# Rotary tables of later layers scaled in three pieces in place of two halves: a one-chip transformer block on eight cores

## The chip, the cores and the metric

The kernel runs on the 8 cores of one Trainium2 chip, the same program on each, with other data. Each core has TensorE (PE, matrix multiplication), VectorE (DVE), ScalarE (ACT), GpSimd (POOL) and SyncE (SP, which issues transfers). Engines run their own instruction lists in order and wait for one another by semaphores. The metric is the device time of the slowest core, in microseconds (us).

## What is computed

One block on a sequence of 2048 tokens of 128 features: a first attention by a running sum of quaternion products, and then a network of six layers with local attention and a gated feed-forward part. The change touches the rotary tables of the six layers:

```python
for i in range(DEPTH):                         # 6 layers
    x = attn_layer(shift_tokens(x), Wqkv[i], q_scale[i], k_scale[i], Wo[i]) + x
    x = ffn_layer(shift_tokens(x), ln_g[i], ln_b[i], W1[i], b1[i], W2[i], b2[i]) + x

# in attn_layer, 16 heads of 64, windows of 32 tokens:
q = l2norm(q) * qs
k = l2norm(k) * ksc
q = q * cos * scale + rotate_half(q) * sin * scale
k = k * cos * inv + rotate_half(k) * sin * inv
```

The factors qs and ksc of a layer are multiplied into the tables (cos and sin, with the scale by position), and the division by the norm is done behind the rotation.

## The kernel before

Each core takes 512 tokens (4 tiles of 128) whose last part it owns. Layers are counted from 0. Layers 0 and 1 run over tiles t = 0 to 3, layers 2 to 5 over t = 1 to 3 only, as the first tile is by then no longer needed: 20 tiles in all, numbered g (`TILES`, `FIRST_TILE`, `LAST_TILE`, `INDEX`).

Each engine has one loop over g, in which the steps of neighbouring tiles are written out in a fixed order, so that up to three tiles are in work at once. What the change touches is POOL's loop (from L459 on). In its turn g it does:

1. `table_half(g + 4)`: if tile g + 4 is tile number j of a layer L (`SPLIT_STEP`) and j is 0 or 1, `tables(L, j)` (L367) multiplies half of that layer's rotary table, two tiles of 256 columns, by the layer's factors, into one of two buffers `tabl`;
2. `add_halves(g + 1, 0, 1)` (L378), one of the four additions of 128x512 that put a rotated q or k together into u;
3. `ffn_inv_deviation(g - 1)` (L398, frs) and `ffn_diagonal(g - 1)` (L403, fdiag), on which the feed-forward part of an earlier tile waits;
4. `fold_squares(g + 1)` (L386), the first step of the sums of squares of q and k;
5. the other two additions for k (L378), and `unit(g + 1, 0)` and `unit(g + 1, 1)` (L393), which multiply u by rn, the inverse norms that VectorE has made from the folded squares;
6. `weights(g + 4)`: for j = 0 to 2, the low part of a third of the layer's projection weights (wlo, L361);
7. `add_halves(g + 2, 0, 0)` (L378).

So the table of one turn stands directly behind the wlo and the first addition of the turn before it. VectorE's `rotate` (L1310) multiplies the projections by `tabl`, and waits by `tabs_ready` (L1306) for the half that holds its tile; the tables wait by `rotated` until the layer two before has been rotated, as they reuse its buffer. VectorE's chain to rn is `square_sums` (L1317), `guard_sums` (L1323) and eight Newton steps (L1083 to L1090), with steps of other tiles between them; the steps on the last tile of a layer have one more instruction for the edge of the sequence (L1377). VectorE makes fvar (L1392), for which frs waits.

Of the kernel before, what the change touches and what calls it, by code (L numbers as in the profile page):

```python
# [17 lines left out]
ALU = mybir.AluOpType  # L18
# [4 lines left out]
SEQ, D, P = 2048, 128, 128  # L23
N = 512
NT = N // P
LAYERS, H, DH, W = 6, 16, 64, 32
# [18 lines left out]
INDEX = {lt: g for g, lt in enumerate(TILES)}  # L45
FIRST_TILE = [min(g for g, (l, t) in enumerate(TILES) if l == L) for L in range(LAYERS)]
LAST_TILE = [max(g for g, (l, t) in enumerate(TILES) if l == L) for L in range(LAYERS)]
OUT_TILES = NT - 1
PARTS = 3

SPLIT_STEP = {FIRST_TILE[L] + j: (L, j) for L in range(1, LAYERS) for j in range(PARTS)}
EDGE = N - FIRST
# [39 lines left out]
def program(nc, x_d, cst_d, qm_d, row_d, c_d, wmod_d, wkv_d, woa_d, tab_d, scl_d, wqkv_d, wo_d, w1_d, w2_d, prm_d,  # L92
            out_d):
    ctx = ExitStack()
    with ctx:
        def sb(name, shape, dt=F32):
            return ctx.enter_context(nc.sbuf_tensor(name, shape, dt))

        def sem(name):
            return ctx.enter_context(nc.semaphore(name))  # L100

        def after(engine, semaphore, count):

            if count > 0:
                engine.wait_ge(semaphore, count)
# [12 lines left out]
        xa = sb("xa", [P, 2 + N])  # L118
        xend = sb("xend", [P, OUT_TILES, P])
        wraw = sb("wraw", [P, 3 * INNER])  # L120
# [7 lines left out]
        scl = sb("scl", [P, LAYERS, 4 * DH])  # L128
        tab = sb("tab", [P, NT, 4 * DH])
        tabl = [sb(f"tabl{i}", [P, NT, 4 * DH]) for i in range(2)]  # L130
# [21 lines left out]
        fvar, frs, exponent, guard = (sb(n, [P, 1]) for n in ("fvar", "frs", "exponent", "guard"))  # L152
        yout = sb("yout", [P, OUT_TILES, D])

# [34 lines left out]
        in_tab, in_scl, in_prm, in_w1_early, zero_row = sem("in_tab"), sem("in_scl"), sem("in_prm"), sem("in_w1_early"), sem("zero_row")  # L189
        in_wqkv = [sem(f"in_wqkv{j}") for j in range(PARTS)]  # L190
        in_wo, in_w1, in_w2 = ([sem(f"{n}{i}") for i in range(2)] for n in ("in_wo", "in_w1", "in_w2"))
# [12 lines left out]
        w_high, w_low, tabs_ready, cleared, frames_cleared, masks_ready = (sem(n) for n in ("w_high", "w_low", "tabs_ready", "cleared", "frames_cleared", "masks_ready"))  # L204
# [3 lines left out]
        squared, rotated, added, sq_summed, ss_guarded, link, folded, inv_ready = (  # L208
            sem(n) for n in ("squared", "rotated", "added", "sq_summed", "ss_guarded", "link", "folded", "inv_ready"))
# [26 lines left out]
        def live(g):  # L236

            return 0 <= g < G

        def needs(g):  # L240

            L, t = TILES[g]
            return INDEX[(L - 1, t)] + 1 if L else 0
# [24 lines left out]
        def _(sp):  # L268
# [10 lines left out]
            sp.dma_start(woa, woa_d).then_inc(in_woa, 16)  # L279
            for j in range(PARTS):  # L280
                sp.dma_start(part(wraw, j), part(wqkv_d[0:P, :], j)).then_inc(in_wqkv[j], 16)
# [5 lines left out]
            def load_rest(L):  # L287
                i, rows = L % 2, slice(L * P, L * P + P)
                sp.dma_start(wo[i][:, :, :], wo_d[rows, :].rearrange("p (k d) -> p k d", d=D)).then_inc(in_wo[i], 16)
                sp.dma_start(w1[i][:, :], w1_d[rows, :]).then_inc(in_w1[i], 16)  # L290
                sp.dma_start(w2[i][:, :, :], w2_d[rows, :].rearrange("p (k d) -> p k d", d=D)).then_inc(in_w2[i], 16)

            def load_wqkv(L, j):

                sp.wait_ge(w_low, PARTS * (L - 1) + j + 1)
                sp.dma_start(part(wraw, j), part(wqkv_d[L * P:L * P + P, :], j)).then_inc(in_wqkv[j], 16)
# [24 lines left out]
            for L in range(2, LAYERS):  # L321
                sp.dma_start(w1_early[L], w1_d[L * P:L * P + P, :]).then_inc(in_w1_early, 16)
            for j in range(PARTS):
                load_wqkv(1, j)
            for g in range(G):
# [5 lines left out]
                if g == FIRST_TILE[L] + 1 and 0 < L < LAYERS - 1:  # L331

                    sp.wait_ge(f_x, 2 * (LAST_TILE[L - 1] + 1))
                    load_rest(L + 1)
            for j in range(OUT_TILES):
                sp.wait_ge(y_ready, j + 1)
                sp.dma_start(out_d[j * P:j * P + P, :], yout[:, j, :]).then_inc(out_done, 16)
            sp.wait_ge(out_done, 16 * OUT_TILES)
            sp.wait_ge(v_frames, 64 * G)

        @block.gpsimd
        def _(pool):
# [15 lines left out]
            def weights_low(L, j):  # L358

                pool.wait_ge(w_high, PARTS * L + j + 1)  # L360
                pool.tensor_tensor(part(wlo[L % 2], j), part(wraw, j), part(whi[L % 2], j), ALU.subtract).then_inc(w_low, 1)  # L361

            def tables(L, h):

                after(pool, rotated, 4 * (LAST_TILE[L - 2] + 1) if L > 1 else 0)
                r = slice(2 * h, 2 * h + 2)
                pool.tensor_tensor(tabl[L % 2][:, r, :], tab[:, r, :], scl[:, L:L + 1, :].broadcast_to([P, 2, 4 * DH]), ALU.mult).then_inc(tabs_ready, 1)  # L367

            def add_halves(g, j, x):

# [75 lines left out]
            for h in range(2):  # L446
                tables(0, h)
# [5 lines left out]
                    weights_low(*SPLIT_STEP[g])  # L453

            def table_half(g):
                if g in SPLIT_STEP and SPLIT_STEP[g][1] < 2:
                    tables(*SPLIT_STEP[g])

            for g in range(-4, G + 1):  # L459
# [222 lines left out]
        def _(pe):  # L682
# [262 lines left out]
            def transpose_o(g, b):  # L945
                pe.wait_ge(o_normed, 2 * g + 1 + b)
                if b == 0:
                    pe.wait_ge(p_evac, 2 * g + 1)
                elif b == 1:
                    pe.wait_ge(p_evac, 2 * g + 2)  # L950
                transpose4(T_BANK[b], o, b, o_trans)
# [60 lines left out]
            def back(j):  # L1012

                g = G - OUT_TILES + j
                pe.wait_ge(f_x, 2 * g + 2)
                pe.transpose(ps[:, j, 0:P], xend[:, j, :], ident).then_inc(back_trans, 1)
# [3 lines left out]
            for g in range(-3, G):  # L1020
# [45 lines left out]
                if live(g + 1):  # L1066
                    transpose_o(g + 1, 1)
            for j in range(OUT_TILES):
                back(j)

        @block.vector
        def _(v):
# [178 lines left out]
            def sum_rest():  # L1251

                v.wait_ge(chain, links[0])
                for t in range(1, NT):
                    sum_terms(t)

            def retr_rest():

                v.wait_ge(retr_done, NT)
                statistics(by_tile(retr)[:, 1:NT, :], 1)  # L1260
                retr_variances(1, NT)

            def normalise_rest():

                add_attention(2, 1, NT, 6)
                statistics(x1[:, 1:NT, :], 1)
                variances(1, NT - 1)
# [8 lines left out]
            def round_x(g):  # L1276

                t = TILES[g][1]
                if g == 0:
                    v.wait_ge(x_started, 1)  # L1280
                    v.wait_ge(x_rest, 1)
                elif g == 1:
                    start_rest()
                    v.wait_ge(x_started, 2)
                    v.wait_ge(x_rest, 3)
                after(v, f_x, 2 * needs(g))
                after(v, qk_projected, 4 * (g - 1))
                after(v, v_projected, 2 * (g - 1))
                v.tensor_scalar(xs[:, g % 2, 0, :], shifted_tokens(xT, t), cst[:, C_ONE:C_ONE + 1], 1.0, ALU.mult, ALU.mult).then_inc(xs_high, 1)
# [7 lines left out]
            def rotate(g, c):  # L1297

                L, t = TILES[g]
                if g == 0 and c == 0:  # L1300
                    sum_rest()
                elif g == 0 and c == 2:
                    retr_rest()
                v.wait_ge(squared, 4 * g + c + 1)
                after(v, added, 4 * g - 2 + 2 * (c // 2))
                v.wait_ge(tabs_ready, 2 * L + 1 + t // 2)  # L1306
                q = ps[:, QK_BANK[c], :].rearrange("p (h d) -> p h d", d=DH).unsqueeze(1).broadcast_to([P, 2, 8, DH])
                j = 2 * (c // 2)
                cs = tabl[L % 2][:, t:t + 1, j * DH:(j + 2) * DH].rearrange("p a (s d) -> p s a d", d=DH).broadcast_to([P, 2, 8, DH])
                v.tensor_tensor(tr[:, c, :, :].rearrange("p s (h d) -> p s h d", d=DH), q, cs, ALU.mult).then_inc(rotated, 1)  # L1310
                if g == 0 and c == 3:
                    normalise_rest()
# [118 lines left out]
            for g in range(-2, G + 1):  # L1431
# [38 lines left out]
                if live(g + 2):  # L1470
                    rotate(g + 2, 0)
                    rotate(g + 2, 1)
                    rotate(g + 2, 2)
# [117 lines left out]
```

## Time and profile before

| | before |
|---|---|
| median of 3 runs | 480.18 us (478.65 to 481.09) |
| the profiled execution | 481.02 us |
| its span (slowest core, 1; the others 474.8 to 477.9) | 479.4 us |
| PE busy | 422.2 us, 88% |
| DVE busy | 360.9 us, 75% |
| ACT busy | 332.7 us, 69% |
| POOL busy | 332.8 us, 69% |
| mean granted clock of TensorE, core 1 | 0.940 |
| chain that ended last, by engine | PE 53%, POOL 19%, issue 12%, DVE 8%, ACT 5% |

The span runs from a core's first to its last instruction; the time has some 1.6 us more. Busy times are sums over the span: they do not say which engine sets the end in a given stretch. The chain that ended last is followed back from the last instruction to what released each step.

### The profile page before, as it was taken

The page shows a single profiled execution, that of the slowest core. Times are in us where ns is not written, and L with a number is a line of the kernel's source. Part 1 is how long each engine was busy: PE and PEld are TensorE (multiplying, and loading weights), DVE is VectorE, ACT ScalarE, POOL GpSimd, SP SyncE. Part 2 cuts the span into 40 slices and gives each one's busy share as a digit, 9 for nine tenths or more (in the row PEclk, how much of TensorE's full clock was granted, in tenths as well). Part 3 has the DMA queues.
Part 4 walks back from the last instruction along what each step waited for, and adds up shares of the span by engine and source line. Part 5 has one row for each costly group of instructions (what it writes and reads, how often), then busy time and mean ns, then how long its engine had stood idle before and what let it go on. Part 6 is the DMA issues. An engine that isn't in the chain of part 4 may idle for free.

```text
span 479.4 us, 12101 instructions; the slowest of 8 cores (474.8 to 479.4 us)
## 1 busy us (share of the span) xinstructions
PE 422.2 (88%) x4599; PEld 336.6 (70%) x4599; DVE 360.9 (75%) x799; ACT 332.7 (69%) x598; POOL 332.8 (69%) x254
## 2 busy tenths in 40 slices
PE   2877779799999998998799989999899999999684
PEld 2644567578778786786687867778677777787663
DVE  4796893878878868888667887887978878878332
ACT  2670134579778778887688977878778778777542
POOL 7599176596696786967959678696696786756200
PEclk9957576999999999999989999999999999999887
DMA  6863531145364461562617625266154443241300
GB/s 168 226 222 115 163 97 37 45 89 125 98 133 99 117 185 60 119 138 85 133 45 223 146 78 133 76 192 175 47 133 116 152 90 93 42 133 57 77 1 16
DMA packets 24775, 53.66 MB, mean 112 GB/s; under 512 B 2800, under 2 KB 7024, under 8 KB 24720
## 3 DMA queue, kind: packets, MB, share of 16 engines
q1 hardware_dynamic: 24720, 52.91, 42.0%
q8 instruction: 37, 0.61, 0.6%
q14 instruction: 18, 0.15, 0.1%
HBM read 42.08 MB, written 10.81 MB: 110 GB/s over the span
## 4 chain that ended last, share of the span: by engine, by line
PE 53%; POOL 19%; issue 12%; DVE 8%; ACT 5%; DMA 2%; SPq 1%; POOLq 0%; DVEq 0%
PE ps L837 11%; PE ps L850 11%; POOL u L378 7%; PE ps L899 6%; PE ps L961 6%; PE ps L941 6%; POOL u L393 5%; PE ps L1000 4%; PE ps L1009 2%; POOL sq L386 2%; ACT pr L599 2%; DMA tr<-in_x 2%; POOL tabl L367 2%; POOL frs L398 1%; POOL fdiag L403 1%
## 5 line engine op out<-in xcount | busy, mean ns | idle before, releaser
L1310 DVE TENSOR_TENSOR tr<-ps,tabl 128x1024 f32<-128x1024 f32 x80 | 96.2, 1222 | 42.2 <-ACT sq L567 42.1
L393 POOL TENSOR_TENSOR u<-u,rn 128x1024 f32<-128x1024 f32 x40 | 75.3, 1904 | 73.7 <-DVE rn L1090 73.7
L378 POOL TENSOR_TENSOR u<-tr 128x512 f32<-128x512 f32 x80 | 100.8, 1276 | 12.8 <-DVE tr L1310 12.8
L567 ACT ACTIVATE sq<-ps 128x512 f32<-128x512 f32 x80 | 47.8, 599 | 50.5 <-PE ps L837 48.4
L837 PE MATMUL ps<-whi,xs 128*128 128x512 f32 x240 | 78.1, 408 | 0.0
L837 PE MATMUL ps<-wlo,xs 128*128 128x512 f32 x120 | 57.7, 481 | 4.5 <-issue 2.9
L837 PEld LDWEIGHTS ps<-whi,xs 128*128 128x128 f32 x240 | 47.5, 198 | 9.6 <-issue 2.9
L595 ACT ACT_TABLE_LOAD x40 | 51.3, 1283 | 0.7
L386 POOL TENSOR_TENSOR sq<-sq 128x1024 f32<-128x1024 f32 x20 | 47.5, 2373 | 5.0 <-ACT sq L567 5.0
L591 ACT ACTIVATE kT<-ps 64x512 f32<-64x512 f32 x80 | 47.2, 589 | 2.2 <-PE ps L850 0.8
L961 PE MATMUL ps<-od,wo 128*128 128x128 f32 x320 | 44.4, 282 | 0.7 <-ACT od L609 0.7
L941 PE MATMUL ps<-vf,pT 128*32 128x128 f32 x1280 | 44.1, 279 | 0.8 <-ACT pT L604 0.7
L899 PE MATMUL ps<-kT,qT 128*32 128x128 f32 x1280 | 43.2, 276 | 1.2 <-ACT kT L591 1.1
L850 PE MATMUL ps<-cst,u 128*128 128x128 f32 x320 | 42.7, 277 | 1.4 <-POOL u L393 1.4
L850 PEld LDWEIGHTS ps<-cst,u 128*128 128x128 f32 x320 | 37.3, 143 | 8.4 <-POOL u L393 4.4
L361 POOL TENSOR_TENSOR wlo<-wraw,whi 128x1024 fp32r<-128x1024 f32 x18 | 42.5, 2366 | 0.0
L961 PEld LDWEIGHTS ps<-od,wo 128*128 128x128 f32 x320 | 38.8, 191 | 4.9 <-issue 4.0
L941 PEld LDWEIGHTS ps<-vf,pT 128*32 128x32 f32 x1280 | 33.1, 111 | 8.4 <-ACT pT L604 4.4
L899 PEld LDWEIGHTS ps<-kT,qT 128*32 128x32 f32 x1280 | 32.5, 109 | 7.4 <-ACT kT L591 5.2
L1338 DVE TENSOR_REDUCE mx<-ps 128x8 f32<-128x512 f32 x40 | 27.5, 687 | 9.5 <-PE ps L899 9.5
L604 ACT ACTIVATE pT<-ps 128x512 f32<-128x512 f32 x40 | 23.5, 588 | 14.9 <-PE ps L850 14.9
L1000 PE MATMUL ps<-fxn,w 128*128 128x128 f32 (+1 forms) x240 | 32.6, 290 | 0.4 <-DVE fxn L1397 0.4
(188 smaller groups left out, 846.0 us busy)
## 6 DMA issues: line engine op xcount, KB each, us to landing
vf<-v_scratch SPq DMA_DIRECT2D x80, 256.0 KB, 5.1
v_scratch<-vs SPq DMA_DIRECT2D x20, 512.0 KB, 2.6
wraw<-in_wqkv SPq DMA_DIRECT2D x18, 512.0 KB, 8.0
wo<-in_wo SPq DMA_DIRECT2D x6, 512.0 KB, 7.2
w<-in_w SPq DMA_DIRECT2D x6, 341.0 KB, 7.6
w<-in_w SPq DMA_DIRECT2D x6, 192.0 KB, 8.6
od<-in_w SPq DMA_DIRECT2D x3, 341.0 KB, 4.0
tr<-in_x SPq DMA_DIRECT2D x3, 256.0 KB, 8.0
```

The lines of the kernel that those rows point to most:

```text
L378: pool.tensor_tensor(uh[:, j, :, :, lo], th[:, j, :, 0, :, lo], th[:, j, :, 1, :, hi], ALU.add).then_inc(added, 1)
L386: pool.tensor_tensor(sh[:, :, 0, :], sh[:, :, 0, :], sh[:, :, 1, :], ALU.add).then_inc(folded, 1)
L393: pool.tensor_tensor(x, x, rn[:, g % 2, j * H:(j + 1) * H].unsqueeze(2).broadcast_to([P, H, DH]), ALU.mult).then_inc((q_normed, k_normed)[ ...
L567: act.activation(sq[:, c * 512:c * 512 + 512], ps[:, QK_BANK[c], :], ACT.Square).then_inc(squared, 1)
L595: act.activation(table_out[:, int(function == ACT.Exp), g:g + 1], table_in[:, :], function)
L837: mm = pe.matmul(ps[:, (QK_BANK + V_BANK)[c], :], xs[:, g % 2, x, :], w[TILES[g][0] % 2][:, cols], start=(i == 0), stop=(i == 2))
L850: mm = pe.transpose(ps[:, bk, j * P:j * P + P], src[:, (4 * b + j) * P:(4 * b + j + 1) * P], ident)
L899: mm = pe.matmul(ps[W * w:W * w + W, S_BANK[b], j * P:j * P + P], qT[:, hp, W * w:W * w + W], kT[:, :, hp, W * w:W * w + 2 * W], start=Fal ...
L941: mm = pe.matmul(ps[W * w:W * w + W, O_BANK[b], j * P:j * P + P], pT[:, hp, W * w:W * w + W], vf[:, :, w, hp * DH:hp * DH + DH], start=Tru ...
L961: mm = pe.matmul(ps[:, Y_BANK, Y_COL:Y_COL + P], wo[L % 2][:, k, :], oT[:, k, :], start=(k == 0), stop=(k == HP - 1))
L1000: mm = pe.matmul(ps[0:KT[k], bank, k * P:k * P + P], w1[L % 2][:, first + P * k:first + P * k + KT[k]], fxn[:, :], start=True, stop=True)
L1310: v.tensor_tensor(tr[:, c, :, :].rearrange("p s (h d) -> p s h d", d=DH), q, cs, ALU.mult).then_inc(rotated, 1)
```

## The change

Layers 2 to 5 have their table scaled in three pieces, one for each of the tiles 1 to 3 that they use, in the turns in which tile j = 0, 1 and 2 of that layer is four ahead; the part for tile 0 is no longer scaled there. Layers 0 and 1 keep two halves of two tiles. A piece waits for the rotation of the tile with the same t in the layer two before. VectorE's wait counts pieces in place of halves.

```diff
+TABLE_PIECES = [[(0, 2), (2, NT)]] * 2 + [[(t, t + 1) for t in range(1, NT)] for _ in range(2, LAYERS)]
...
+        def table_count(L, t):
+
+            return sum(len(p) for p in TABLE_PIECES[:L]) + 1 + sum(t1 <= t for _, t1 in TABLE_PIECES[L])
...
             def tables(L, h):
 
-                after(pool, rotated, 4 * (LAST_TILE[L - 2] + 1) if L > 1 else 0)
-                r = slice(2 * h, 2 * h + 2)
-                pool.tensor_tensor(tabl[L % 2][:, r, :], tab[:, r, :], scl[:, L:L + 1, :].broadcast_to([P, 2, 4 * DH]), ALU.mult).then_inc(tabs_ready, 1)
+                t0, t1 = TABLE_PIECES[L][h]
+                after(pool, rotated, 4 * (INDEX[(L - 2, t1 - 1)] + 1) if L > 1 else 0)
+                pool.tensor_tensor(tabl[L % 2][:, t0:t1, :], tab[:, t0:t1, :], scl[:, L:L + 1, :].broadcast_to([P, t1 - t0, 4 * DH]), ALU.mult).then_inc(tabs_ready, 1)
...
             def table_half(g):
-                if g in SPLIT_STEP and SPLIT_STEP[g][1] < 2:
+                if g in SPLIT_STEP and SPLIT_STEP[g][1] < len(TABLE_PIECES[SPLIT_STEP[g][0]]):
                     tables(*SPLIT_STEP[g])
...
-                v.wait_ge(tabs_ready, 2 * L + 1 + t // 2)
+                v.wait_ge(tabs_ready, table_count(L, t))
```

An interval, in the captions below, runs from one start of `fold_squares` (L386) on POOL to the next. A, B, C and Z are kinds of interval by what POOL has in them: A the first table of a layer and a wlo, B the second table and a wlo, C a wlo alone, Z a table alone.

## Rows read from the trace of the kernel before

**Rows 1.** Spans of the cores: microseconds from first to last instruction, mean granted clock.

```profile
core 0: 475.5 us, clock 0.952
core 1: 479.4 us, clock 0.940
```

**Rows 2.** Groups of POOL by line: busy us, mean ns of one, idle before.

```profile
L361 POOL TENSOR_TENSOR wlo<-wraw,whi 128x1024 fp32r<-128x1024 f32 x18 | 42.5, 2366 | 0.0
L367 POOL TENSOR_TENSOR tabl<-tab,scl 128x512 f32<-128x512 f32 x12 | 15.2, 1270 | 0.2 <-DVE rowsum L1193 0.2
```

**Rows 3.** POOL in order of time, interval A: start, duration, instruction [idle before].

```profile
318.65 2.37 POOL L386 TENSOR_TENSOR sq<-sq 128x1024 f32<-128x1024 f32 x1
320.98 2.51 POOL L378 TENSOR_TENSOR u<-tr 128x512 f32<-128x512 f32 x2
327.39 3.77 POOL L393 TENSOR_TENSOR u<-u,rn 128x1024 f32<-128x1024 f32 x2 [3.91 <-DVE rn L1090]
331.12 2.37 POOL L361 TENSOR_TENSOR wlo<-wraw,whi 128x1024 fp32r<-128x1024 f32 x1
333.45 1.26 POOL L378 TENSOR_TENSOR u<-tr 128x512 f32<-128x512 f32 x1
334.68 1.26 POOL L367 TENSOR_TENSOR tabl<-tab,scl 128x512 f32<-128x512 f32 x1
335.91 1.28 POOL L378 TENSOR_TENSOR u<-tr 128x512 f32<-128x512 f32 x1
337.15 0.56 POOL L398 TENSOR_TENSOR frs<-fvar,exponent 128x1 f32<-128x1 f32 x1
337.81 0.61 POOL L403 TENSOR_SCALAR fdiag<-cst,frs 128x128 f32<-128x128 f32 x1
338.39 2.37 POOL L386 TENSOR_TENSOR sq<-sq 128x1024 f32<-128x1024 f32 x1
```

**Rows 4.** Busy us (instructions) between two folds: B, C, B with a pause, neither.

```profile
core 1: us, PE busy (x) PEld busy (x) DVE busy (x) ACT busy (x) POOL busy (x), PEclk, DMA share, GB/s
338.39:357.89 19.50, 18.12 (x220) 14.72 (x220) 15.56 (x33) 15.52 (x29) 15.74 (x12) 1.00 0.39 109
357.89:376.71 18.82, 18.15 (x220) 14.70 (x220) 15.29 (x33) 15.06 (x27) 14.54 (x11) 1.00 0.51 143
219.51:241.27 21.76, 18.17 (x220) 15.16 (x221) 15.47 (x33) 14.85 (x27) 15.76 (x13) 0.99 0.44 98
414.43:433.28 18.85, 18.30 (x220) 14.64 (x220) 15.41 (x34) 14.77 (x27) 12.29 (x10) 1.00 0.31 86
```

**Rows 5.** POOL in order of time, interval B.

```profile
340.71 2.51 POOL L378 TENSOR_TENSOR u<-tr 128x512 f32<-128x512 f32 x2
346.89 3.77 POOL L393 TENSOR_TENSOR u<-u,rn 128x1024 f32<-128x1024 f32 x2 [3.66 <-DVE rn L1090]
```

**Rows 6.** VectorE in order of time: the guard in two turns, an edge mask.

```profile
322.94 0.59 DVE L1323 TENSOR_SCALAR ss<-ss,guard 128x32 f32<-128x32 f32 x1
326.02 0.21 DVE L1377 TENSOR_SCALAR xT<-xT,cst 64x1 f32<-64x1 f32 x1
342.19 1.08 DVE L1323 TENSOR_SCALAR ss<-ss,guard 128x32 f32<-128x32 f32 x1
```

**Rows 7.** POOL in order of time, interval C.

```profile
366.39 3.77 POOL L393 TENSOR_TENSOR u<-u,rn 128x1024 f32<-128x1024 f32 x2 [3.66 <-DVE rn L1090]
375.47 0.57 POOL L398 TENSOR_TENSOR frs<-fvar,exponent 128x1 f32<-128x1 f32 x1 [0.52 <-DVE fvar L1392]
```

**Rows 8.** POOL in order of time, prologue: tensor_tensor of three sizes.

```profile
24.61 0.72 POOL L431 TENSOR_TENSOR pT<-pT 128x256 f32<-128x256 f32 x1
26.22 0.46 POOL L435 TENSOR_TENSOR vs<-w,mod 128x128 f32<-128x128 f32 x1
27.71 1.28 POOL L256 TENSOR_TENSOR tabl<-od,u 128x512 f32<-128x512 f32 x1
30.41 0.84 POOL L260 TENSOR_TENSOR tabl<-tabl,pT 128x256 f32<-128x256 f32 x1
```

**Rows 9.** POOL in order of time, interval Z: frs.

```profile
160.15 0.57 POOL L398 TENSOR_TENSOR frs<-fvar,exponent 128x1 f32<-128x1 f32 x1 [0.94 <-DVE fvar L1392]
```

**Rows 10.** TensorE in order of time: the pause.

```profile
239.71 0.39 PE L837 MATMUL ps<-wlo,xs 128*128 128x512 f32 x1 [2.89 <-issue]
```

## The prediction, written before the changed kernel was run

> **What bounds the kernel now.** I read the spans of the cores first, then GpSimd's (POOL's) groups, then POOL's instructions in order of time. From the spans [rows 1] take that core 1 is the slowest, 479.4 us, and core 0 3.9 us shorter. From the groups [rows 2] take what POOL does beside its work for each tile: twelve table scalings of 128x512 at 1.27 us and eighteen low-part subtractions (wlo) at 2.37 us. Then I cut the run at each start of fold_squares (L386, once in a tile) and looked at how long an interval is, and what is in it. From the first table of layer 2 on (layers counted from 0) there are four kinds. Z has a table and no wlo: once, the first table of layer 2. A has the first table of a layer and the wlo of the layer ahead of it: 3 times (layers 3 to 5), 19.74 us in [rows 3]. B has the second table and a wlo: 4 times (layers 2 to 5), 19.50 us in [rows 4]. C has a wlo alone: 4 times, 18.82 us in [rows 4], as long as the 18.85 of an interval in which POOL has neither (the last of [rows 4]).
>
> So intervals with a table and a wlo are 0.7 to 0.9 us longer than the rest, and the rest run at a floor of about 18.84 us that doesn't depend on POOL's extra work. The busy times say what the floor is: TensorE is busy 18.15 us of 18.82 in C, at a granted clock of 1.00 (its 2.4 GHz level), VectorE 15.3, POOL 14.5 [rows 4].
>
> In A and B POOL is the bound, though it is busy only 15.7 us of 19.5 [rows 4]. Step by step in A [rows 3]: fold to the first multiplication by rn 8.74 (318.65 to 327.39), two multiplications 3.73, wlo 2.33, u 1.23, table 1.23, u 1.24, frs and fdiag 1.24: 19.74, the whole interval, with a single wait in it, the one for rn. In B that stretch is 8.50 (338.39 to 346.89) [rows 3, 5], the rest is the same, and the sum is 19.50. The wait for rn is not slack. VectorE's guard (L1323) ends at 342.19 + 1.08 = 343.27, just behind POOL's second u (340.71 + 2.51 = 343.22); a tile earlier it takes 0.59 in place of 1.08, and again ends (323.53) just behind the second u (320.98 + 2.51 = 323.49) [rows 3, 5, 6]. The Newton steps for rn start behind it. So the fold, POOL's two u, VectorE's Newton chain and POOL's rest form one loop, and what is taken from the table comes off the interval until the floor is reached. A's extra 0.24 is an edge mask (L1377, 0.21) that VectorE has inside the Newton chain there [rows 6].
>
> The Trainium skill has a rule for this tie ("SBUF — State Buffer", Who interferes with whom): VectorE and GpSimd share a pair of SBUF ports as an exclusive lock, and tensor_scalar is among VectorE's forms that can take it. By that rule the guard stands until POOL has finished an instruction, which the trace agrees with (0.59 and 1.08 us for one form, with one common end); rn is then tied to the fold and the gain comes through, as the sum below has it. If the guard had only VectorE's order to follow, the gain would turn into a longer wait ahead of L393, the second rival.
>
> In C the table is missing and POOL has 0.52 us left, the wait of frs for fvar [rows 7]; without that wait C would be 18.30.
>
> **The change, part by part.** Elements: layers 2 to 5 now scale 3 x 256 columns in place of 2 x 512; layers 0 and 1 stay. Eight instructions of 128x512 become twelve of 128x256. The pieces stand at the same place of POOL's order (ahead of the second u), in three successive turns, so Z, A and B keep a shorter one and C gets one that it did not have.
>
> The price of a piece. The trace has no table of 128x256. Nearest are three plain POOL tensor_tensor of 128x256, 0.72 us each; a line through 128x128 (0.46) and 128x512 (1.28) gives 0.73 [rows 8]. One after the other the 512s start every 1.23 us with durations of 1.27, so 0.04 goes off: 0.69 for a piece. Lower bound: half of 1.23, 0.62 (nothing fixed in it). Upper bound: the strided additions of 128x256 in the prologue, 0.84 [rows 8], less 0.04, 0.80. I take 0.69, as the table's rows are contiguous like those of 0.72.
>
> A and B. Each loses 1.23 - 0.69 = 0.54: A becomes 19.20, B 18.96. Both stay above the floor of 18.84, so nothing else is late next. 3 x 0.54 + 4 x 0.54 = 3.78 us.
>
> C. The piece uses up the 0.52 of wait and adds 0.17: C becomes 18.99, POOL-bound. 4 x 0.17 = 0.68 us lost. If the cover of 0.52 were gone, it would be 0.69 each, 2.8 us.
>
> Z. frs waits 0.94 us there [rows 9], and the interval has no wlo: nothing, at both prices.
>
> Waits. The tables' wait on rotated now names earlier tiles, but POOL has by then multiplied tiles that were rotated later still (the table of 334.68 has no idle time ahead of it [rows 3]), so it was met before and is met now: nothing. VectorE's wait on tabs_ready (in rotate) is for a piece made two of its turns ahead of use, the third as well: nothing. If it were late, the rotation and all behind it on VectorE would wait. No DMA is moved.
>
> The pause. On core 1 TensorE stands still for 2.89 us ahead of 239.71 with nothing to wait for, in a B interval that is 21.76 us long (219.51 to 241.27) [rows 4, 10]. The squares that the fold reads come late by it, so the pause sets the interval's end there, and the 0.54 is lost.
>
> The sum. A core without the pause: -3.78 + 0.68 = -3.10. Core 1: -3.10 + 0.54 = -2.56. The profiled execution took 481.02 us (span 479.4 and 1.6 around it), 0.84 above the median of 480.18, so its own time becomes 478.5; the median less 2.56 is 477.6, and less 3.10 is 477.1. Which core is last in another execution hangs on the pause, so I take 477.5, nearer to the first. With the piece at 0.62 the two become -3.26 and -3.87 (476.9 to 476.3); at 0.80, -1.46 and -1.89 (478.7 to 478.3).
>
> **The rivals.**
>
> 1. The piece is dear. At 0.80 the result is 478.7 (core 1). For it: 0.84 is a measured POOL duration at 128x256. Against: those rows are strided, and the contiguous ones are 0.72.
>
> 2. Nothing comes through: 480.2. POOL's shorter order only lengthens its wait for rn. For it: TensorE is 18.1 us busy beside it, in B as in C [rows 4]. Against: fold to L393 is 8.50 at the start of B (from 338.39) and of C (357.89 to 366.39) alike [rows 3, 5, 7], though these are 19.50 and 18.82 long, so it runs from the fold and not from the other engines' period. That the change does not shorten the instructions at all falls under this case too.
>
> 3. The pause stays away: 475. Core 0, without it, has a span of 475.5 [rows 1]. If executions of the changed kernel miss it, 480.18 - 3.10 - 2 = 475.1. For it: it is in no order that the kernel sets. Against: nothing in the change touches it, and the lowest of the three runs, 478.65, is only 1.5 under the median.
>
> 4. Slower, through C. The new piece comes in four turns that had 0.52 us left. Core 1's break-even is where 6 x (1.23 - d) = 4 x (d - 0.52): d = 0.95. Above that price the third piece costs more than the shorter two give. At d = 1.23 (a POOL instruction that costs the same at half the size) C becomes 19.53 and the time 480.18 + 4 x 0.71 = 483.0. Against: POOL's times follow the size from 0.46 to 1.28 us [rows 8].
>
> **How the numbers follow.** Forecast 0.60 (476.3 to 478.2), dear piece 0.14, nothing 0.10, no pause 0.10, slower 0.06. The range: from no pause, mostly, to beyond the dear piece, 475.2 to 479.4; left out are most of "nothing" and "slower" and the low end of "no pause". What a measurement of this kernel can tell from no change is about 0.5%, 2.4 us (below 477.8). Faster: three quarters of the forecast, no pause and a little of the dear piece, 0.58. Same: the rest of these with "nothing", 0.36. Slower 0.06.
>
> **What would show each step.** Twelve instructions of 128x256 at 0.7 us at the table's line for layers 2 to 5, beside four of 128x512. Intervals between folds of 19.2, 19.0 and 19.0 us in place of 19.74, 19.50 and 18.82; fold to L393 still 8.5 to 8.7; no idle time ahead of frs in C. Were fold to L393 longer by what the table lost, the second rival holds; were A and B at 18.84, the floor binds earlier than I say; were C above 19.1, the piece is dearer. I would be wrong most easily through the pause: it is worth as much as the whole change.

## The result, and the profile after

The changed kernel takes 474.53 us (median of 4 runs, 473.92 to 475.24) beside 480.63 for the kernel before on the same chip: a ratio of 0.987, interval 0.983 to 0.992. The forecast was 477.5 (475.2 to 479.4): the sign was right, and the gain is 6.1 us where 2.7 were forecast. Medians of times are over all executions; the ratios, and the medians of spans further down, leave out those in which one die ran at a lower clock and took over 1% longer. Line numbers on POOL are 7 higher than before (L386 is now L393, L367 is L374, L393 is L400, L398 is L405).

The spans of two cores of the profiled execution (473.92 us), core 1 and the slowest, beside [rows 1]:

```profile
core 1: 471.5 us, clock 0.954
core 4: 472.3 us, clock 0.944
```

All eight now lie between 471.5 and 472.3; before they lay between 474.8 and 479.4. So two things have happened: the fastest core gained 3.3 us, and the spread fell from 4.6 us to 0.8.

Busy times, and the chain that ended last, of core 4:

```profile
PE 420.9 (89%) x4579; PEld 333.9 (71%) x4599; DVE 358.3 (76%) x799; ACT 332.6 (70%) x598; POOL 331.4 (70%) x258
PE 75%; ACT 9%; DVE 8%; issue 3%; POOL 2%; DMA 2%; SPq 1%; POOLq 0%; DVEq 0%
```

TensorE's part of the chain went from 53% to 75%, POOL's from 19% to 2%, "issue" from 12% to 3%. That doesn't mean that POOL has stopped being the bound in A, B and C: e6 below shows that every microsecond added to it there still comes through.

Groups of POOL by line and shape, core 4 (as [rows 2]):

```profile
L374 POOL TENSOR_TENSOR tabl<-tab,scl 128x256 f32<-128x256 f32 x12 | 8.8, 737 | 0.0
L374 POOL TENSOR_TENSOR tabl<-tab,scl 128x512 f32<-128x512 f32 x4 | 5.1, 1277 | 0.8 <-DVE rowsum L1200 0.8
```

Twelve pieces at 0.737 us: the line through [rows 8] gave 0.73.

POOL in order of time on core 4: parts of an interval A (from 312.45), B (from 331.67) and C (from 350.62), as in [rows 3, 5, 7]:

```profile
312.45 2.38 POOL L393 TENSOR_TENSOR sq<-sq 128x1024 f32<-128x1024 f32 x1
321.21 3.77 POOL L400 TENSOR_TENSOR u<-u,rn 128x1024 f32<-128x1024 f32 x2 [3.90 <-DVE rn L1097]
...
328.48 0.76 POOL L374 TENSOR_TENSOR tabl<-tab,scl 128x256 f32<-128x256 f32 x1
329.17 1.29 POOL L385 TENSOR_TENSOR u<-tr 128x512 f32<-128x512 f32 x1
...
331.67 2.38 POOL L393 TENSOR_TENSOR sq<-sq 128x1024 f32<-128x1024 f32 x1
...
340.17 3.77 POOL L400 TENSOR_TENSOR u<-u,rn 128x1024 f32<-128x1024 f32 x2 [3.66 <-DVE rn L1097]
...
350.62 2.38 POOL L393 TENSOR_TENSOR sq<-sq 128x1024 f32<-128x1024 f32 x1
...
359.13 3.77 POOL L400 TENSOR_TENSOR u<-u,rn 128x1024 f32<-128x1024 f32 x2 [3.66 <-DVE rn L1097]
...
366.42 0.73 POOL L374 TENSOR_TENSOR tabl<-tab,scl 128x256 f32<-128x256 f32 x1
...
368.34 0.57 POOL L405 TENSOR_TENSOR frs<-fvar,exponent 128x1 f32<-128x1 f32 x1
```

A piece moves the next instruction by 0.69 (328.48 to 329.17). Fold to L400 is 8.76, 8.50 and 8.51, as before. In C, frs has no idle time left ahead of it, where it had 0.52.

The same intervals A, B and C, and one with neither, as in [rows 4]:

```profile
core 4: us, PE busy (x) PEld busy (x) DVE busy (x) ACT busy (x) POOL busy (x), PEclk, DMA share, GB/s
312.45:331.67 19.22, 18.41 (x219) 14.49 (x220) 15.83 (x34) 15.97 (x29) 15.22 (x13) 1.00 0.53 142
331.67:350.62 18.95, 18.37 (x219) 14.63 (x220) 15.30 (x33) 15.47 (x29) 15.20 (x12) 1.00 0.43 113
350.62:369.59 18.97, 18.36 (x219) 14.64 (x220) 15.54 (x34) 15.73 (x29) 15.21 (x12) 1.00 0.53 135
407.33:426.19 18.86, 18.27 (x219) 14.63 (x220) 15.41 (x34) 14.77 (x27) 12.30 (x10) 1.00 0.34 86
```

A is 19.22, B 18.95, C 18.97 (19.20, 18.96 and 18.99 in the prediction). From the fold of tile 7 to the last fold a core without a pause took 230.8 to 230.9 us and now takes 227.8 to 228.0; the two intervals of layer 2 ahead of that give 0.4 more. That is 3.4 us, against 3.10 in the sum. The other part of the gain is the pause: on no core does the profile now put a wait of TensorE in the loop down to "issue" for over 0.24 us, where core 1 had 2.89 [rows 10], core 2 1.79 and core 4 1.24. (Before, every core also had such waits of 0.4 to 0.6 us ahead of L1009 in A and B; the program waits there for fg, and they went with POOL's longer turn.) Why the pause went is the question of most of the experiments.

### The profile page after: what moved, and what is told of

Same layout as the page of the kernel before. It is cut to its first block, busy times and chain, and to the rows that moved or that the text cites. A ratio compares the mean times of both kernels' runs of the same rounds, so it can differ in the third digit from the quotient of the medians.

```text
span 472.3 us, 12085 instructions; the slowest of 8 cores (471.5 to 472.3 us)
## 1 busy us (share of the span) xinstructions
PE 420.9 (89%) x4579; PEld 333.9 (71%) x4599; DVE 358.3 (76%) x799; ACT 332.6 (70%) x598; POOL 331.4 (70%) x258
## 4 chain that ended last, share of the span: by engine, by line
PE 75%; ACT 9%; DVE 8%; issue 3%; POOL 2%; DMA 2%; SPq 1%; POOLq 0%; DVEq 0%
PE ps L844 16%; PE ps L857 16%; PE ps L906 9%; PE ps L948 8%; PE ps L968 8%; PE ps L1007 6%; ACT pr L606 4%; PE ps L1016 4%; ACT vs L579 2%; PE ps L976 2%; DMA tr<-in_x 2%; PE ps L897 1%; PE ps L981 1%; ACT tr L495 1%; PE ps L807 1%
## 5 line engine op out<-in xcount | busy, mean ns | idle before, releaser
L400 POOL TENSOR_TENSOR u<-u,rn 128x1024 f32<-128x1024 f32 x40 | 75.4, 1906 | 73.1 <-DVE rn L1097 73.1
L844 PE MATMUL ps<-whi,xs 128*128 128x512 f32 x240 | 76.9, 402 | 0.0
L844 PE MATMUL ps<-wlo,xs 128*128 128x512 f32 x120 | 57.1, 475 | 1.9 <-DVE xs L1302 1.5
L844 PEld LDWEIGHTS ps<-whi,xs 128*128 128x128 f32 x240 | 46.5, 194 | 6.7
L393 POOL TENSOR_TENSOR sq<-sq 128x1024 f32<-128x1024 f32 x20 | 47.6, 2380 | 2.0 <-ACT sq L574 2.0
```

The source lines that it names most:

```text
L393: pool.tensor_tensor(sh[:, :, 0, :], sh[:, :, 0, :], sh[:, :, 1, :], ALU.add).then_inc(folded, 1)
L400: pool.tensor_tensor(x, x, rn[:, g % 2, j * H:(j + 1) * H].unsqueeze(2).broadcast_to([P, H, DH]), ALU.mult).then_inc((q_normed, k_normed)[ ...
L844: mm = pe.matmul(ps[:, (QK_BANK + V_BANK)[c], :], xs[:, g % 2, x, :], w[TILES[g][0] % 2][:, cols], start=(i == 0), stop=(i == 2))
```

## The experiments

### The price of a piece, and the floor

**Tables left out** (e3). Two layers' tables serve all six: no piece at all from layer 2 on.

```diff
-TABLE_PIECES = [[(0, 2), (2, NT)]] * 2 + [[(t, t + 1) for t in range(1, NT)] for _ in range(2, LAYERS)]
+TABLE_PIECES = [[(0, 2), (2, NT)]] * 2 + [[] for _ in range(2, LAYERS)]
...
-            return sum(len(p) for p in TABLE_PIECES[:L]) + 1 + sum(t1 <= t for _, t1 in TABLE_PIECES[L])
+            return 4 if L > 1 else 2 * L + 1 + t // 2
```

> The changed kernel without the scaling of the tables of layers 2 to 5 (these layers use the tables of layers 0 and 1, which is what is left out). Theory (POOL's loop, and a floor of 18.84 us that POOL does not set): all intervals between folds from the second layer on fall to 18.8 to 18.9; a core without a pause ends 2.1 us earlier than with three pieces (3 x 0.36 + 8 x 0.13), so spans of 469.5 to 470.2 and a time of 472.4. Rival (POOL sets the floor too): intervals with a wlo fall to 18.3 to 18.5 and the time to 468 to 470. Rival (the gain of the change is no matter of the tables): 474.5 or more.

Measured: 473.35 us, 0.986 [0.983, 0.989] of before. Windows of core 7:

```profile
331.29:350.11 18.82, 18.06 (x220) 14.34 (x218) 14.95 (x32) 15.64 (x28) 14.54 (x11) 1.00 0.49 114
350.11:368.95 18.84, 18.31 (x220) 14.64 (x220) 15.41 (x34) 15.70 (x28) 14.59 (x11) 1.00 0.52 141
```

With no table the undisturbed intervals are 18.82 to 18.88, so the floor is 18.84, and POOL doesn't set it. The time missed its expectation of 472.4: the intervals lost 1.9 us against the changed kernel, the time only 1.2. The slowest core, 7, had a pause of 0.65 us again, which is part of what is missing.

**Two pieces, not three** (e4). Only the half that no layer from 2 on uses is dropped: A keeps 128x512, B has 128x256, C has none.

```diff
-TABLE_PIECES = [[(0, 2), (2, NT)]] * 2 + [[(t, t + 1) for t in range(1, NT)] for _ in range(2, LAYERS)]
+TABLE_PIECES = [[(0, 2), (2, NT)]] * 2 + [[(1, 3), (3, NT)] for _ in range(2, LAYERS)]
```

> The changed kernel with two pieces for layers 2 to 5: tiles 1 and 2 in the first turn (128x512), tile 3 in the second (128x256), none in the third. Theory (POOL's loop): intervals A 19.74 as before, B 18.96, C 18.83 as before; a core without a pause gains 4 x 0.54 = 2.2 us against before, spans of 472.6 to 473.4, time 475 to 476 without a pause and up to 478 with one. Rival (the number of pieces is what helps, by spreading them): B as before, no gain, 477 without a pause.

Measured: 478.87 us, 0.996 [0.994, 0.999]. Windows of A, B and C on core 5:

```profile
312.78:332.54 19.76, 18.36 (x220) 14.49 (x220) 16.36 (x35) 16.58 (x30) 15.76 (x12) 1.00 0.43 114
332.54:351.51 18.97, 18.12 (x220) 14.72 (x220) 15.01 (x32) 14.96 (x28) 15.21 (x12) 1.00 0.43 112
351.51:370.37 18.86, 18.41 (x220) 14.63 (x220) 15.42 (x34) 15.60 (x28) 14.58 (x11) 1.00 0.51 142
```

The intervals are as expected; the time is 0.9 above the 478 expected with a pause. Four cores paused, by 1.5 to 2.6 us (one of them a second time, five turns on, by 1.75), as core 0 in TensorE's order of time shows:

```profile
238.40 0.39 PE L844 MATMUL ps<-wlo,xs 128*128 128x512 f32 x1 [2.60 <-issue]
```

The four cores without a pause have spans of 472.8 to 473.8, the others 476.1 to 477.2. This kernel tells the two parts of the gain apart: cheaper tables alone don't take the pause away. One execution of each kernel was traced, but the others agree: the slowest core's span is 476.1 us or more in every execution of this kernel, and 472.3 to 473.6 in the four of the changed one.

**Each piece twice** (e6), the second time into a spare tile.

```diff
             def tables(L, h):
...
+                if L > 1:
+                    pool.tensor_tensor(spare[:, (3 * L + h) % 4:(3 * L + h) % 4 + 1, :], tab[:, t0:t1, :], scl[:, L:L + 1, :].broadcast_to([P, t1 - t0, 4 * DH]), ALU.mult)
```

> The changed kernel with each piece of layers 2 to 5 scaled once more into a tile that nobody reads, ahead of the real one. Theory (the piece lies on POOL's loop in all three kinds of interval): each interval longer by the pitch of one piece, 0.69: A 19.89, B 19.65, C 19.65, so 11 x 0.69 = 7.6 us more than the changed kernel, 482. Rival (there is still slack in some of them, or POOL's wait for rn gives way): 1 to 5 us more, 476 to 479.

Measured: 482.62 us, 1.007 [1.005, 1.009]; A 19.90, B 19.64, C 19.66, with no pause over 0.7 us on any core. Windows of A, B and C on core 0:

```profile
317.70:337.60 19.90, 18.17 (x220) 14.56 (x220) 16.25 (x34) 15.93 (x29) 15.89 (x14) 1.00 0.43 117
337.60:357.24 19.64, 18.13 (x220) 14.72 (x220) 15.60 (x33) 15.50 (x29) 15.88 (x14) 1.00 0.42 109
357.24:376.90 19.66, 18.11 (x220) 14.72 (x220) 16.01 (x34) 15.74 (x29) 15.90 (x14) 1.00 0.51 135
```

Each interval is 0.68 to 0.69 longer than in the changed kernel. In all three kinds POOL is the bound, and a piece costs what its pitch is.

**The piece in POOL's wait for rn** (e5), in place of behind it: it would then be hidden, if nothing on VectorE minds.

```diff
-                if live(g + 4):
+                if live(g + 4) and TILES[g + 4][0] < 2:
                     table_half(g + 4)
...
+                    if live(g + 4) and TILES[g + 4][0] > 1:
+                        pool.wait_ge(ss_guarded, g + 2)
+                        table_half(g + 4)
                     unit(g + 1, 0)
```

> The changed kernel with each piece of layers 2 to 5 moved to another place of POOL's order: behind the last two additions u, ahead of the multiplications by rn, and with a wait until VectorE's guard is done. POOL stands there 3.7 us for rn in each turn. Theory (POOL's loop runs through that wait, so a piece of 0.69 us in it is hidden): all intervals from the second layer on fall to the floor of 18.84; 3 x 0.36 + 8 x 0.12 = 2.0 us less than the changed kernel on every core, time 472.5. Rival (the piece holds up VectorE's Newton steps, which read two operands beside it): rn comes up to 0.69 later, intervals stay at 18.96 to 19.2, time 474.5.

Measured: 479.32 us, 1.000 [0.998, 1.002]. All intervals with a piece became 19.24 to 19.33, where 18.84 was expected and 18.96 to 19.2 by the rival, so both missed. That is 3.3 us more than in the changed kernel, and two cores paused by 1.5 us at a later turn; the time is 4.8 us up. POOL in order of time on core 0, in an interval C from a fold at 352.66:

```profile
357.63 0.72 POOL L374 TENSOR_TENSOR tabl<-tab,scl 128x256 f32<-128x256 f32 x1
361.59 3.77 POOL L400 TENSOR_TENSOR u<-u,rn 128x1024 f32<-128x1024 f32 x2 [3.24 <-DVE rn L1100]
370.68 0.57 POOL L405 TENSOR_TENSOR frs<-fvar,exponent 128x1 f32<-128x1 f32 x1 [0.53 <-DVE fvar L1402]
```

VectorE in order of time beside it, the first Newton step, and then the same step in the changed kernel (core 4, fold at 350.62):

```profile
357.80 0.59 DVE L1093 TENSOR_SCALAR rn<-ss 128x32 int32<-128x32 int32 x1
```

```profile
355.76 0.16 DVE L1090 TENSOR_SCALAR rn<-ss 128x32 int32<-128x32 int32 x1
```

The first Newton step takes 0.59 us in place of 0.16 and ends (358.39) with POOL's piece (358.35). Fold to L400 becomes 8.93 in place of 8.51, by the same 0.42. Behind it the piece is gone from POOL's order, but frs then waits 0.53 for fvar, which VectorE makes behind the same chain. So the wait for rn is no room for POOL work: what runs there holds up the engine that POOL waits for. The Trainium skill ("SBUF — State Buffer", Who interferes with whom) counts tensor_scalar among the forms that can take the shared pair of ports, where the second to come is blocked for a whole instruction; the trace agrees, with the 0.59 and the common end.

### The pause

```profile
q1 hardware_dynamic: 879, 2.14, 48.9%
q14 instruction: 1, 0.01, 0.1%
```

No packet of q8 in it. The same in the changed kernel, core 4, in the 18 us from 218 to 236 (fold at 217.36):

```profile
q1 hardware_dynamic: 864, 2.10, 44.4%
q8 instruction: 1, 0.02, 0.3%
q14 instruction: 1, 0.01, 0.2%
```

Here it is: its packet starts at 225.6, 8.2 us behind the fold.

In each turn SP issues four loads of vf and one of wraw, 1.5 MB together, the first of them 8.05 to 8.10 us behind the fold on every core of every kernel of the table (in e7 wraw's comes later); the first packets come at 9.4 to 9.8 us. The table is worked out from the packets of q8: when the packet of the load in question starts (most take 0.9 to 1.5 us), counted from the start of the fold of tile 8, and the longest pauses of TensorE behind it.

| kernel | load's packet starts, us behind the fold | pauses over 0.7 us |
|---|---|---|
| before | 7.9 (one core), 12.2 to 17.7 (seven) | 2.89, 1.79, 1.24 |
| after | 7.9 to 8.6 | none |
| e3, tables left out | 8.1 to 8.7 | none |
| e6, each piece twice | 8.7 to 9.4 | none |
| e4, two pieces | 11.6 to 17.4 | 2.60, 1.79, 1.79, 1.51 |
| e1, before with 32 more in the prologue | 7.3 to 7.9 | none |
| e11, before with 32 more in the loop | 7.3 to 7.4 | none |
| e10, after with 256 more | 8.2 to 8.7 | none |
| e9, after with 192 more | 16.0 to 17.5 | none |
| e7, before, wraw 9 us later | 13.9 to 15.4 | 0.71 |
| e8, after, wraw loaded twice | 7.9 to 8.7, one core 14.3 | none at this place |
| e2, after with 224 more in the prologue | 8.2 to 9.0, one core 12.2 | none |

So the load either starts ahead of the turn's transfers, by 9.4, or comes through at 11.6 to 17.7, and the pauses of over 1 us stand only where it starts at 16 us or later.

Each pause also ends by the load. TensorE stops 17.3 us behind the fold, in all eight pauses of the table and one of 0.61 in e7 ahead of the same matmul (L837; L838 or L844 in other kernels), and its weights are loaded by then, as core 1 of the kernel before shows:

```profile
236.65 0.19 PEld L837 LDWEIGHTS ps<-wlo,xs 128*128 128x128 f32 x1
239.71 0.41 PEld L837 LDWEIGHTS ps<-whi,xs 128*128 128x128 f32 x2 [2.86 <-issue]
```

It goes on 1.35 to 1.54 us after the end of the load's packet, however late that is. Five more pauses, of 0.65 to 1.75 us and each five turns on (one in e3, e4 and e8, two in e5), end 1.33 to 1.51 us after one. So what TensorE waits for there is this load, and a load whose packet ends by some 15.8 us costs nothing (17.3 less 1.5, an estimate). The experiments move the load or the transfers.

**32 more PE instructions** in the kernel before: 16 small matmuls in the prologue (e1), or four in each of four early turns (e11).

```diff
+            pe.wait_ge(masks_ready, 3)
+            pe.wait_ge(v_copied, GROUPS)
+            for _ in range(16):
+                pe.matmul(ps[:, 2, 0:P], identb[:, :], maskb[:, 0, 0:2, :].rearrange("p h n -> p (h n)"), start=True, stop=True)
             pe.wait_ge(bound_done, 1)
```

```diff
             def mask_scores(g):
...
+                for _ in range(4 if 3 <= g < 7 else 0):
+                    pe.matmul(ps[:, S_BANK[0], 0:32], identb[:, :], maskb[:, m, 0, 0:32], start=True, stop=True)
```

> The kernel before with 32 more TensorE instructions (16 small matmuls whose result nobody reads) in the prologue, where TensorE waits for GpSimd. Nothing else moves. Theory (late instructions): the 2.89 us pause of TensorE on core 1 is a load of its instructions (16 KB, 256 of them, every 10 us) that comes up at about the moment at which a tile's transfers start and then stands behind them; 32 instructions let it come up 1.25 us earlier against those transfers, so the pause goes: all spans at 474.8 to 475.6 us, the time 476.5 to 477.5 against 480.6 of before. Rival (chance): pauses come anyhow, and one to three cores show one of 1 to 3 us: 479 to 482. Rival (POOL's order makes the pause): the same 479 to 482, as POOL's order is that of before.

> The kernel before with 4 such matmuls in each of the four turns: 32 PE instructions more, as in the run with 32 in the prologue, without touching the prologue. Theory: the load ahead of the burst on all cores (7.3 to 8.0 us behind the fold), no pause; slowest core 476 to 477.5 where it was 478 to 479.4, so 477.5 to 478.7 us in time. Rival (the pause has nothing to do with the count): pauses of 1 to 3 us on two or three cores as before, 480 us.

Measured: e1 479.49 us, 0.999 [0.997, 1.000]; e11 478.98, 0.998 [0.997, 0.9995]. In both the load was in time on all eight cores and no pause over 0.7 us was left, so where the load stands in the count of instructions matters. In time both missed: e1 by 2.0 us (its fold of tile 7 starts 0.6 us later, by the median of the cores, and four cores take 0.5 to 1.2 us more from the last fold to the end; why is not shown), and e11 by 0.3. Over the runs of e11 the slowest core has a median span of 477.05, beside 478.2 for the kernel before.

**192 and 256 more** in the changed kernel (e9, e10): 24 or 32 of the same matmuls in each of the four turns.

> The changed kernel with 24 small matmuls (128x128 by 128x32, 48 PE instructions with their weight loads) added ahead of the mask matmuls in each of the turns of tiles 3 to 6: 192 PE instructions more before the place of the pause, none near it. Theory (the pause comes where a 16 KB load of TensorE's instructions, 256 of them, comes up behind the start of a turn's transfers): 192 more is 64 fewer in the count by 256, some 2.7 us of a turn with 440 PE instructions in 18.9 us, so the load that came 7.9 to 8.6 us behind the fold of tile 8 would come up at 10.6 to 11.3, behind the first packets (9.4): late (11 to 18) on most cores, and a pause of 1 to 3 us on some of them; the spans of the cores then spread by 1 to 3 us. Rival (the shorter intervals themselves keep the pause away, whatever the instruction count): the load in time on all cores or the pause absent, all spans within 1 us, as in the changed kernel.

> The same with 32 matmuls in each of the four turns: 256 PE instructions more, so the same place in the count by 256 as the changed kernel. Theory: the load at 7.9 to 8.6 us behind the fold of tile 8, in time on all cores, no pause over 0.6 us, spans within 1.2 us of one another; the added matmuls themselves cost more than in the run with 24 (a third more). Rival (any added work in the earlier turns brings the pause back): pauses as in the run with 24.

Measured: e9 476.89 us, 0.994 [0.991, 0.996]; e10 478.00, 0.996 [0.994, 0.998]. With 256 the load stands where the changed kernel has it; with 192 it is late on all eight cores. That is the count by 256, as expected; the spans of e10 did not come within 1.2 us of one another (472.4 to 476.4), though no core paused. And no core of e9 paused, where 1 to 3 us were expected on some, as its waits for "issue" from 200 to 425 us on core 5 show (three of 0.2 us):

```profile
PE ps L1018 <- issue: 0.6, 3, 0.2
```

So being late is not enough: what counts is how long TensorE lives on what it has. With 192 more, 64 short of 256, it runs out 64 instructions behind the matmul of L844 at which the pauses stand. By the order of its instructions in the trace (waits counted) that place is passed at 22.5 us in e9, and the latest packet there ends at 18.6. The same order puts the place 256 ahead of the matmul at 7.5 us, in the kernel before and in the changed one alike; moved in this way it is 7.1 in e1 and e11 and 11.0 in e9, and the loads that came in time in these kernels started 0.2 to 1.9 us behind it. The Trainium skill ("Advanced Engine Details and Errata", ISA Cache) has lines of 16 KB, 256 instructions, and only two of them. The trace agrees with the size (37 loads, and 256 more instructions bring the load to the same place); by two lines a load is asked for when one line is used up and needed 256 instructions on, which fits the 7.5 and the 17.3 us, though no run here changes the number of lines.

**The transfers moved** in the kernel before (e7): the load of wraw waits until the turn's fdiag is done, and load_rest comes ahead of it.

```diff
+                if g == FIRST_TILE[L] + 1 and 0 < L < LAYERS - 1:
...
+                    load_rest(L + 1)
                 if g + 2 in SPLIT_STEP and SPLIT_STEP[g + 2][0] + 1 < LAYERS:
                     split, j = SPLIT_STEP[g + 2]
+                    sp.wait_ge(f_diag, g)
                     load_wqkv(split + 1, j)
-                if g == FIRST_TILE[L] + 1 and 0 < L < LAYERS - 1:
...
-                    load_rest(L + 1)
```

> The kernel before with SyncE issuing the load of the next projection weights (512 KB in each turn of layers 1 to 4) some 9 us later, behind a wait on POOL's fdiag, so that it no longer follows directly on the four transfers of the values. POOL's and TensorE's orders are those of before. Theory (TensorE's pause is a load of its instructions that stands behind these transfers): no instruction load is more than 17 us behind the last one, the pause goes; the fastest core stays at 474.9 and the median core at 475.5 to 476.1, the slowest falls from 478.4 to 476.7, the time from 480.2 to 478.2. Rival (chance, or POOL's order): slowest core 478.4, time 480.2.

Measured: 478.00 us, 0.996 [0.995, 0.998], as expected. The load is still late on all cores, behind the vf loads, but its packet starts by 15.4; the longest pause is 0.71, and the slowest core's median span is 476.2 in place of 478.0. So with half a megabyte fewer ahead of it the load comes through early enough for all but two cores, and nearly so for these: it is the turn's own transfers that hold it up.

Two kernels were meant to bring the pause back into the changed kernel.

**Twice the wraw loads** (e8).

```diff
...
+                    sp.dma_start(more_w[:, :], part(wqkv_d[(split + 1) * P:(split + 2) * P, :], j)).then_inc(in_more, 16)
```

> The changed kernel with each of these weight loads made once more, into a tile that nobody reads, directly behind the first. Theory (late instructions): the transfers of a turn take some 2.3 us longer (0.5 MB at 220 GB/s), and instruction loads that fall in them come later by that; pauses of 1 to 4 us are back on some cores, the slowest core comes to 475 to 478 (the median core 472 to 474), time 477 to 480. Rival (transfers have no part in the pause): 474.5.

Measured: 475.74 us, 0.992 [0.988, 0.997]: missed. Seven of eight loads came ahead of the transfers, so their size had nothing to act on; one core paused once, 1.2 us, at another turn. The traced execution is the fastest of six (474.16 to 478.31, and one of 484.78), so whether the others paused is not known.

**224 more in the prologue** (e2): 112 matmuls at e1's place.

> The changed kernel with 224 more TensorE instructions (112 small matmuls whose result nobody reads) in the prologue, where TensorE waits for GpSimd. 224 is 32 short of one load of 256, so each load comes up 1.25 us later against the transfers. Theory (late instructions): in the changed kernel the load at 225.6 us came just ahead of the transfers; now it stands behind them, and the pause of 1 to 3 us is back around 235 to 240 us: spans of 473 to 475, the time 476 to 478. Rivals (chance; POOL's order): no pause, 474.5.

Measured: 480.61 us, 1.000 [0.999, 1.002], and no pause came back. The load was not moved behind the transfers as meant: it starts at 8.2 to 9.0 us on seven cores and at 12.2 on one, not 1.25 us later than in the changed kernel. By the order of instructions the place for it is passed at 8.5 us, so that order holds to some 0.3 us only; and as TensorE would run out at 20.8, no pause was due here. The prologue was later, too (the fold of tile 7 starts at 200.9 to 204.9 us in place of 197.7 to 199.7), so the time says nothing on the loop; e9 and e10 put the same question where the prologue is left alone.

## Why the prediction was wrong, step by step

**The price of a piece**: 0.69, measured 0.69. **A and B**: 19.20 and 18.96, measured 19.22 and 18.95; e6 and e4 give the same price on its own. **C**: 18.99, measured 18.97; frs's wait was used up as said. **Z and the waits**: nothing, and nothing. **The floor**: 18.84, and e3 shows it; that it is TensorE's rests on its busy time, 18.1 to 18.4 us of it, and on no experiment. **The loop through rn**: fold to L393 stayed at 8.5 to 8.8, so what the table lost came through, and e5 shows how firmly VectorE hangs on POOL there. The sum for a core without the pause was 3.10; measured 3.4: by the medians over the cores A and B lost 0.55 to 0.56 each in place of 0.54, and C grew by 0.11 to 0.13 in place of 0.17.

**The pause** is the step that failed. It was kept on core 1, with the words "nothing in the change touches it". It went away on every core, and the time fell to the third rival, 475.1, which had a chance of 0.10, below the range's lower end of 475.2. The rival's ground, that the pause "is in no order that the kernel sets", missed as well: 32 instructions added far ahead take it away (e1, e11). The prediction read the row [rows 10] and stopped at its label: a wait for "issue" in which the profile shows nothing was taken for a mishap of the execution. But a pause by 2.89 us at one place, and two more at the same place on other cores, has a cause, and the trace had it: 19 us without a packet on q8, beside a turn's 1.5 MB of transfers. With that view the prediction could have seen a load within a microsecond of the start of the transfers, on one side of it on one core and on the other on seven, and so a pause that any change of the intervals may bring or take. No step of the prediction leads to its going, so this part of the gain is luck: of the kernels with other table work, e3 and e6 lose the pause as well, and e4 keeps it.

What the pause is worth on the slowest core: e7 gives 1.8 us (478.0 to 476.2), e11 1.15 (478.2 to 477.05). With the 3.4 of the loop that makes 4.6 to 5.2 of a gain of 6.1, whose interval is 4.0 to 8.1. The 480.63 is a median of four executions; over the 17 to 23 beside the experiments, on three chips, the slowest core's median span is 478.0 to 478.4, and 472.9 in the changed kernel, so 5.1 to 5.5 by that. What is left can't be told from the start and the end of the spans, which differ from core to core in both kernels (the fold of tile 7 starts at 197.9 to 199.9 before and 197.7 to 199.7 after; from the last fold to the end it is 45.1 to 46.1 before and 44.5 to 46.1 after).

One thing stays open: why the load of the changed kernel comes up ahead of the transfers on all cores and that of the kernel before on one only. The counts of instructions are the same, and so is TensorE's order of time behind the fold from 5.7 us on, with the place 256 instructions ahead of the stop at 7.5 us in both; the length of the intervals alone isn't it, as e4 (A 19.76) is late on all cores and e6 (A 19.90) on none. The margin is some tenths of a microsecond, and no view shows which of TensorE's steps asks for the load.

## What to carry to other kernels

A stall that the profile puts down to nothing ("issue") at one place on several cores is to be followed into the DMA queues, the instruction queue among them, before it is called chance; a change that shifts the order of work by tenths of a microsecond can then be worth a third to a half of the work that it saves, as here (1.2 to 1.8 us beside 3.4). Cutting an instruction of the engine that bounds an interval pays in full until the next engine's floor, here 18.84 us, and a filler of the same size costs in full. A gap in which an engine waits for another is no free room if the filler holds that other engine up.

## What was not expected of the hardware

TensorE's instruction loads of 16 KB stand behind data transfers: where one came up with the 1.5 MB of a turn its packet started at 11.6 to 17.7 us, the others' at 7.3 to 9.4, and where it started at 16 us or later TensorE, out of instructions at 17.3, stood still for 1.2 to 2.9 us, until some 1.4 us behind the packet's end; only where the program has it run out later (e9, 22.5) did it not. 32 instructions more, far ahead in the program, took the load ahead of the transfers on all cores, and 256 left it where it was. A VectorE instruction of 128x32 that takes 0.16 us took 0.59 beside a POOL piece of 0.72.
